# A recurrent three-layer kernel on one core: the RNN one step behind the first LSTM, its input products folded into the step, all products of x early and through DRAM

## The chip, the cores and the metric

The kernel runs on one core of a Trainium2 chip. The metric is the device time of one execution in microseconds. The kernel before takes 1492.48 us (median of three runs, 1491.23 to 1493.01).

## The reference

x is (8, 256, 256): 8 sequences, T = 256 tokens, D = 256. Four layers are added to it one after the other. L0 and L3 are LSTMs over the tokens, L1 is a plain RNN, L2 a mixture of four experts (two chosen per sequence, by a gate that reads the mean of all tokens) and a shared one. All start from `h0 = cond_1024`.

```python
def lstm(x, h0, Wx, Wh, b):              # L0 and L3
    xz = einsum('ntd,dk->ntk', x, Wx) + b
    z = xz_t + prev_h @ Wh               # (8, 1024)
    i, f, o = sigmoid(ai), sigmoid(af), sigmoid(ao); g = tanh(ag)
    next_c = f * prev_c + i * g
    next_h = o * tanh(next_c)
def rnn(x, h0, Wx, Wh, b):               # L1
    next_h = tanh(x_t @ Wx + b + prev_h @ Wh)
x = x + L0(x);  x = x + L1(x);  x = x + L2(x, cond);  x = x + L3(x)
```

So L1 at token t needs L0's token t. L2's experts need L1's tokens, but the gate needs all of them, and L3's first step needs the gate's weights: that is the one point where everything must be finished.

## The kernel before, in words

Every engine has one instruction stream, written out by Python loops; semaphores order the engines. The 256 LSTM steps of L0 are the units u = 0 to 255 of the program; then 33 units of drain; then the gate; then the 256 steps of L3 (units from SECOND = 289). A block is 32 steps.

**An LSTM step.** TensorE multiplies h (as two fp16 parts, h16) by Wh (as two fp16 parts, wh16, scaled by a power of two): 32 matmuls of 16 columns, the first 16 after half 0 of h, the rest after half 1 (`lstm_step`). They add onto x's part of z, which two identity matmuls (`lay_xz`) put into the banks z_half for 8 steps at once. VectorE sums the two parts (zs), ScalarE takes the tanh of the gates (cell), VectorE makes prod, cell and o_scaled, ScalarE tanh_c, VectorE h_seq and the two parts of h. That is one closed loop, once per step.

**The RNN** runs RNN_LAG = 33 steps behind. At the end of a block VectorE makes rnn_x = x + h for 32 tokens, TensorE multiplies it by Wx1 (`rnn_products`), ScalarE takes it out to rnn_xz, and in each step 8 matmuls (`rnn_step`) of rnn_h with Wh1 follow; VectorE scales and adds in two steps (`rnn_z`, `rnn_sum`), ScalarE takes tanh, VectorE splits it (`rnn_high`, `rnn_low`). After L0's last step the RNN has 33 steps of its own, the drain.

**Products of x.** In block n the 16 products of x by Wx for block n+1 (fp32, 256 columns, four "fills" of four) run at fixed slots; VectorE takes them to xz.

**Experts.** 576 up and 576 down products (fp32, 256 columns; each of them is two MATMUL records in the profile), in 36 runs of 32. A planner (`room`, `products_in`) deals them out to units: 3 per unit less what else TensorE has in it (ROOM_FIRST), and 4 less that in L3's steps (ROOM_SECOND), from the unit after a block's RNN is done. It puts 402 of them in L0's steps, 96 in the drain and 654 in L3's, where they end at step 201.

**Between.** The drain also splits L3_Wh into its parts (`in_drain`). Then come sums over tokens (`sum_span`), a chain of small VectorE instructions for the gate, the sum of block 0's experts (`combine`), the first 16 products of L3, and L3's first step.

SyncE issues all DMAs: weights of the experts at the start, and expert outputs to DRAM and back.

Of the kernel before, what the change touches and what calls it, by code (L numbers as in the profile page):

```python
# [37 lines left out]
P = 128  # L38
# [7 lines left out]
RNN_LAG = BLOCK + 1  # L46
# [3 lines left out]
PRODUCTS_SLOT = 9  # L50
# [6 lines left out]
ROOM_SECOND = 4  # L57
H_SCALE = 256.0
# [5 lines left out]
def cond_residual_kernel(nc, x, cond_1024, L0_Wx, L0_Wh, L0_b, L1_Wx, L1_Wh, L1_b, gate_w, gate_b, time_w, time_b,  # L64
# [12 lines left out]
    FILLS = HALVES * GATES // 2  # L77
    BANK = 2 * TOK
# [41 lines left out]
    UNITS = SECOND + T  # L120

    def other_products(u):
# [4 lines left out]
        if u < SECOND:  # L127
            return 4 * (u == DRAIN)
# [3 lines left out]
    def room(u):  # L132
        return max((ROOM_FIRST if u < SECOND else ROOM_SECOND) - other_products(u), 0)

# [47 lines left out]
    with ExitStack() as ctx:  # L182
# [13 lines left out]
        wx1 = sb("wx1", [P, HALVES, D])  # L196
        wh1 = sb("wh1", [P, HALVES, D])
        wh1_16 = sb("wh1_16", [P, PARTS, HALVES, D], F16)
# [3 lines left out]
        vec = sb("vec", [P, P])  # L202
        gate_w_sb = sb("gate_w_sb", [P, 3 * HALVES, E])
# [7 lines left out]
        w_max = sb("w_max", [P, 3])  # L211
        w_top = sb("w_top", [P, 3])
# [6 lines left out]
        ident_z = sb("ident_z", [P, 2, P])  # L219
# [3 lines left out]
        xT = sb("xT", [P, 2, BLOCK, HALVES, B])  # L223
        xz = sb("xz", [P, 2, HALVES, BLOCK, GATES, B])
# [9 lines left out]
        rnn_x = sb("rnn_x", [P, 2, BLOCK, HALVES, B])  # L234
        rnn_xz = sb("rnn_xz", [P, BLOCK, HALVES, B])
        rnn_h = sb("rnn_h", [P, 2, BLOCK, HALVES, B])
        rnn_h16 = sb("rnn_h16", [P, HALVES, PARTS, B], F16)
        first_rnn = sb("first_rnn", [P, COLS])
        first_h3 = sb("first_h3", [P, GATES * COLS])
        rnn_zt = sb("rnn_zt", [P, HALVES, B])  # L240
        rnn_zs = sb("rnn_zs", [P, HALVES, B])

        x1 = sb("x1", [P, T, HALVES, B])
        hid = sb("hid", [P, 4, BANK])
        y = sb("y", [P, NE, BLOCK, HALVES, B])

        sums = sb("sums", [P, 3, HALVES, B])
# [993 lines left out]
```

## Time and profile before

| | us |
|---|---|
| median of three runs | 1492.48 |
| profiled execution, its own time | 1491.57 |
| its span | 1489.8 |
| mean granted TensorE clock, share of full | 0.887 |
| TensorE matmul, busy | 1307.0 |
| VectorE, busy | 1153.3 |
| ScalarE, busy | 610.5 |

The span is what all rows below are counted in; the profiled execution's own time is 1.8 us more. A busy share of TensorE is not a share of its peak, as matmuls are pipelined and their ends modelled; where one instruction starts and where the next one starts says more. A clock of 1.00 is 2.4 GHz, 0.50 is 1.2 GHz.

### The profile page before, as it was taken

What the parts mean: (1) busy time and instruction counts of PE and PEld (TensorE: products, weight loads), DVE (VectorE), ACT (ScalarE), POOL (GpSimd) and SP (SyncE); (2) the same over time, 40 slices, a digit from 0 to 9 for tenths busy, and PEclk for the clock granted to TensorE, in tenths of its full rate; (3) what the DMA queues carried; (4) which work ended last, traced back from release to release, by engine and by line L of the source; (5) the groups of instructions that cost most, each with busy time, mean ns of one, the idle gap of its engine ahead of it and who ended that gap; (6) DMA issues with size and microseconds to landing.
All of it is one profiled execution on the core that took longest, in us unless ns stands there. A gap on an engine that the chain in (4) does not pass through costs nothing.

```text
span 1489.8 us, 56096 instructions
## 1 busy us (share of the span) xinstructions
PE 1307.0 (88%) x21727; PEld 1091.3 (73%) x21727; DVE 1153.3 (77%) x8539; ACT 610.5 (41%) x2695; POOL 1.9 (0%) x10
## 2 busy tenths in 40 slices
PE   4695789999999999998895999999999999995643
PEld 4474567777777777776664888888888888884443
DVE  3777888888888888878756777878787787878765
ACT  0333334444444444444331444444444444443332
POOL 0000000000000000000000000000000000000000
PEclk9555559999999999999997999999999999996655
DMA  8300000000000000000101001010100101010000
GB/s 273 132 2 9 2 3 3 17 10 17 10 17 10 17 10 9 4 10 10 37 15 57 24 9 52 16 38 23 38 23 10 51 16 52 9 52 16 9 2 9
DMA packets 24264, 41.93 MB, mean 28 GB/s; under 512 B 2664, under 2 KB 12476, under 8 KB 23996
## 3 DMA queue, kind: packets, MB, share of 16 engines
q1 hardware_dynamic: 23996, 38.34, 7.6%
q8 instruction: 170, 2.79, 0.8%
q14 instruction: 98, 0.80, 0.2%
HBM read 26.80 MB, written 11.53 MB: 26 GB/s over the span
## 4 chain that ended last, share of the span: by engine, by line
PE 76%; DVE 18%; issue 3%; ACT 3%; POOL 0%; DVEq 0%; POOLq 0%; ACTq 0%
PE z_half L466 32%; PE up L466 16%; PE down L466 15%; PE bulk L466 9%; DVE zs L902 3%; PE z_rnn L466 3%; DVE prod L908 2%; DVE h_seq L926 2%; DVE h L931 1%; DVE cell L914 1%; DVE rnn_zt L962 1%; ACT cell L736 1%; DVE rnn_zs L968 1%; DVE o_scaled L919 1%; ACT tanh_c L743 1%
## 5 line engine op out<-in xcount | busy, mean ns | idle before, releaser
L466 PEld LDWEIGHTS z_half<-h,wh 128*128 128x128 f16 x16384 | 471.5, 98 | 271.5 <-DVE h L931 232.1
L466 PE MATMUL z_half<-h,wh 128*128 128x16 f16 x16384 | 498.7, 171 | 129.4 <-DVE h L931 124.4
L736 ACT ACTIVATE cell<-zs 128x32 f32<-128x32 f32 x1024 | 220.0, 229 | 642.4 <-DVE zs L902 642.4
L902 DVE TENSOR_REDUCE zs<-z_half 128x32 f32<-128x64 f32 x1024 | 217.7, 224 | 206.5 <-PE z_half L466 198.4
L466 PE MATMUL up<-x,up_w 128*128 128x256 f32 x1152 | 309.2, 390 | 0.0
L466 PE MATMUL down<-hid,down_w 128*128 128x256 f32 x1152 | 309.0, 390 | 0.0
L743 ACT ACTIVATE tanh_c<-cell 128x8 f32<-128x8 f32 x1024 | 209.7, 205 | 102.3 <-DVE cell L914 69.8
L466 PEld LDWEIGHTS up<-x,up_w 128*128 128x128 f32 x1152 | 207.7, 190 | 22.6
L466 PEld LDWEIGHTS down<-hid,down_w 128*128 128x128 f32 x1152 | 207.1, 190 | 22.3
L908 DVE SCALAR_TENSOR_TENSOR prod<-cell 128x16 f32<-128x16 f32 x1024 | 174.0, 170 | 27.6 <-ACT cell L736 1.6
L931 DVE TENSOR_TENSOR h<-h_seq,h 128x8 f16<-128x8 f32 x1024 | 170.8, 167 | 21.5 <-DVE h L927 0.8
L914 DVE SCALAR_TENSOR_TENSOR cell<-prod 128x8 f32<-128x8 f32 x1024 | 168.3, 164 | 9.9
L926 DVE TENSOR_TENSOR h_seq<-o_scaled,tanh_c 128x8 f32<-128x8 f32 x1024 | 168.2, 164 | 3.1 <-ACT tanh_c L743 2.1
L919 DVE TENSOR_SCALAR o_scaled<-cell 128x8 f32<-128x8 f32 x1024 | 168.2, 164 | 0.0
L927 DVE TENSOR_TENSOR h<-o_scaled,tanh_c 128x8 f16<-128x8 f32 x1024 | 163.1, 159 | 1.7 <-issue 1.7
L768 ACT ACTIVATE hid<-up,vec 128x256 f32<-128x256 f32 x288 | 118.6, 462 | 0.0
L466 PE MATMUL bulk<-xT,wx 128*128 128x256 f32 x256 | 102.0, 497 | 1.2 <-DVE xT L986 1.2
L466 PE MATMUL bulk<-rnn_x,wx 128*128 128x256 f32 x320 | 92.8, 424 | 6.0 <-DVE rnn_x L361 5.7
L466 PE MATMUL z_rnn<-rnn_h,wh 128*128 128x16 f16 x2048 | 89.4, 170 | 8.0 <-DVE rnn_h L979 8.0
L749 ACT ACTIVATE rnn_h<-rnn_zs 128x16 f32<-128x16 f32 x256 | 55.2, 216 | 99.8 <-DVE rnn_zs L968 99.8
L466 PE MATMUL z_half<-xz,ident_z 128*128 128x256 f32 x256 | 80.1, 442 | 7.3 <-DVE xz L894 3.0
L466 PEld LDWEIGHTS z_rnn<-rnn_h,wh 128*128 128x128 f16 x2048 | 70.1, 97 | 17.7 <-DVE rnn_h L979 17.5
(107 smaller groups left out, 634.7 us busy)
## 6 DMA issues: line engine op xcount, KB each, us to landing
expert_out<-y SPq DMA_DIRECT2D x36, 256.0 KB, 2.0
wh<-expert_out SPq DMA_DIRECT2D x36, 256.0 KB, 4.9
up_w<-in_L_cond_ew_dram SPq DMA_DIRECT2D x4, 1024.0 KB, 13.0
down_w<-in_L_cond_ew_dram SPq DMA_DIRECT2D x4, 1024.0 KB, 12.1
wh<-in_L_cond_Wh_dram SPq DMA_DIRECT2D x2, 1024.0 KB, 6.0
x_rows<-in_x_dram SPq DMA_DIRECT2D x16, 128.0 KB
wx<-in_L_cond_Wx_dram SPq DMA_DIRECT2D x2, 1024.0 KB, 6.1
out_dram<-out_rows SPq DMA_DIRECT2D x16, 128.0 KB
```

Source lines behind the costliest of these rows:

```text
L466: return nc.tensor.matmul(out_ap, lhsT, rhs, start=start, stop=stop, skip_group_check=True)
L736: nc.scalar.activation(cell[:, m, 1:1 + GATES].rearrange("p g b -> p (g b)"), zs[:, m].rearrange("p g b -> p (g b)"), ACT.Tanh, scale=gate ...
L743: nc.scalar.activation(tanh_c[:, m], cell[:, m, 0], ACT.Tanh, scale=0.5).then_inc(cell_tanh, 1)
L749: nc.scalar.activation(rnn_h[:, parity, slot], rnn_zs[:], ACT.Tanh).then_inc(rnn_tanh, 1)
L768: last = nc.scalar.activation(hid[:, q % 4, j * TOK:(j + 1) * TOK], up_ps[q % 2][:, j * TOK:(j + 1) * TOK], ACT.Gelu_apprx_tanh, bias=bias)
L902: nc.vector.reduce_sum(zs[:, m], z_of(slot, m).rearrange("p g a b -> p g b a"), AX_X).then_inc(zs_ready, 1)
L908: nc.vector.scalar_tensor_tensor(prod[:, m], cell[:, m, 2:4], 1.0, cell[:, m, 0:2], ALU.add, ALU.mult).then_inc(prod_ready, 1)
L914: nc.vector.scalar_tensor_tensor(cell[:, m, 0], prod[:, m, 0], 0.5, prod[:, m, 1], ALU.mult, ALU.add).then_inc(cell_ready, 1)
L919: nc.vector.tensor_scalar(o_scaled[:, m], cell[:, m, GATES], 1.0, H_SCALE / 2, ALU.add, ALU.mult).then_inc(o_ready, 1)
L926: nc.vector.tensor_tensor(h_seq[:, slot, m], o_scaled[:, m], tanh_c[:, m], ALU.mult).then_inc(h_parts, 1)
L927: nc.vector.tensor_tensor(h16[:, m, 0], o_scaled[:, m], tanh_c[:, m], ALU.mult).then_inc(h_parts, 1)
L931: nc.vector.tensor_tensor(h16[:, m, 1], h_seq[:, slot, m], h16[:, m, 0], ALU.subtract).then_inc(h_ready, 1)
```

## The change

- **RNN_LAG is 1.** The RNN's step for token t stands in L0's step t+1. Its x part is x·Wx1 + b alone, and the part of h is added in the step: 8 more matmuls, of h16 by Wx1 (split into fp16 parts like Wh1, one scale for both). `rnn_z` is gone: `rnn_sum` is a reduction of two parts like zs, and ScalarE's tanh has the scale. An identity matmul of 128 columns lays the x part for 8 steps.
- **All products of x in the first 63 steps.** A planner (`place`, `early_in`) deals out 4+1 fills for each of the blocks 1 to 7 (140 products and 7 groups of transposes), up to 3 per step. ScalarE takes out fills 0, 2 and 4, VectorE 1 and 3. Blocks 2 to 7 are stored to DRAM (`store_fills`) and read back a block ahead (`load_xz`). Experts start after that (EARLY_END = 63); x itself goes into x1, and x1 is completed in place.
- **L3's weights are split in the last block** (`prepare_l3`), gate by gate, one small instruction per step, into the bytes of wh; the raw weights come through wx.
- The drain is one unit, with 8 expert products (ROOM_DRAIN). The planner has 490 products in L0's steps, 8 in that unit and 654 in L3's, ending at step 201 again.
- The sums over tokens are made piece by piece. Expert weights are loaded one by one in the first 30 steps. Block 0's expert outputs are read back into wh16's bytes, so only after L0's last product.

```diff
-RNN_LAG = BLOCK + 1
+RNN_LAG = 1
+ROOM_DRAIN = 8
...
             slot = u % BLOCK
-            return ((x_product_at(slot) is not None) + 2 * (slot % LAID == LAID - 1) + 2 * (slot == 2) +
-                    4 * (slot == 0 and u > 0))
+            return 2 * (slot % LAID == LAID - 1) + (slot % LAID == RNN_LAG) + 2 * (first_h3_at(u) is not None)
...
     def room(u):
+        if u == DRAIN:
+            return ROOM_DRAIN
         return max((ROOM_FIRST if u < SECOND else ROOM_SECOND) - other_products(u), 0)
...
+    for n in range(1, BLOCKS):
+        for fill in range(EARLY_FILLS):
+            if fill == 2 and n + 1 < BLOCKS:
+                xT_unit[n + 1] = place(2, ("x", n + 1, 0, 0))
...
+            for r in range(2 * HALVES):
+                fill_unit[n, fill] = place(1, ("fill", n, fill, r))
...
+            for j in range(2):
+                (dve_fills if fill in (1, 3) else act_fills)[fill_unit[n, fill] + 1 + j].append((n, fill, j))
+    EARLY_END = unit + 1
...
-        unit = max(unit, BLOCK * (c + 1) + RNN_LAG)
+        unit = max(unit, BLOCK * (c + 1) + RNN_LAG + 1, EARLY_END)
...
+            def load_xz(n):
+
+                for fill in range(EARLY_FILLS):
+                    sp.wait_ge(fill_stored[fill], 16 * (n - 1))
...
+                sp.dma_start(xz[:, n % 2].rearrange("p f t g b -> p (f t g b)"),
+                             xz_dram[n, :, 0:FILLS].rearrange("p f c -> p (f c)")).then_inc(xz_loaded, 16)
...
                 if n > 0:
                     sp.wait_ge(x2_op, combined_before(n))
+                else:
+
+                    sp.wait_ge(z_ready, HALVES * T)
...
                 for k in range(HALVES):
                     for m in range(HALVES):
                         for a in range(PARTS):
-                            last = mm(z1[:, m * PARTS * B:(m + 1) * PARTS * B], wh1_16[:, a, k, m * P:(m + 1) * P],
-                                      rnn_h16[:, k].rearrange("p a b -> p (a b)"), k == m == a == 0, k == a == 1)
+                            last = mm(z[:, m].rearrange("p a b -> p (a b)"), w1_16[:, a, 0, k, m * P:(m + 1) * P],
+                                      h16[:, k].rearrange("p a b -> p (a b)"), False, t == 0 and k == a == 1)
+                if t > 0:
+                    pe.wait_ge(rnn_h_ready, t)
+                    for k in range(HALVES):
+                        for m in range(HALVES):
+                            for a in range(PARTS):
+                                last = mm(z[:, m].rearrange("p a b -> p (a b)"),
+                                          w1_16[:, a, 1, k, m * P:(m + 1) * P],
+                                          rnn_h16[:, k].rearrange("p a b -> p (a b)"), False, k == a == 1)
...
+            def take_fill(n, fill, j):
+
+                bank = early_bank(n, fill) if n > 0 else bulk[fill % 2]
+                if j == 0:
+                    dve.wait_ge(fill_ps, EARLY_FILLS * n + fill + 1)
+                    if n > 2:
+                        dve.wait_ge(fill_stored[fill], 16 * (n - 2))
...
+            dve.wait_ge(scale_chain, done)
+            split_low(up_scale[:, 1:2], w1[:], w1_16[:]).then_inc(w1_split, 1)
...
+            end_x1(BLOCKS - 1, 1)
+            sum_piece(BLOCKS - 1, 1)
+            dve.wait_ge(sum_part, sum(len(parts) for parts in SUM_PIECES))
+            then(nc.vector.reduce_sum(sums[:].rearrange("p n h b -> p n (h b)"),
+                                      sum_parts[:].rearrange("p n i c -> p n c i"), AX_X))
```

How the instructions stand on the two engines that wait for each other (x16 and the like are counts; h is h16, wh is wh16, w_16 the split weights of L1).

TensorE, two steps of L0 in the middle of its blocks with expert products. Before:

```order
L466 MATMUL z_half<-h,wh 128x16 x32
L466 MATMUL z_rnn<-rnn_h,wh_16 128x16 x8
L466 MATMUL up<-x,up_w 128x256 x3
L466 MATMUL z_half<-h,wh 128x16 x32
L466 MATMUL z_rnn<-rnn_h,wh_16 128x16 x8
L466 MATMUL down<-hid,down_w 128x256 x3
```

and now:

```order
L564 MATMUL z_half<-h,wh 128x16 x32
L564 MATMUL z_rnn<-h,w_16 128x16 x8
L564 MATMUL z_rnn<-rnn_h,w_16 128x16 x8
L564 MATMUL down<-hid,down_w 128x256 x3
L564 MATMUL z_half<-h,wh 128x16 x32
L564 MATMUL z_rnn<-rnn_xz,ident_z 128x16x8
L564 MATMUL z_rnn<-h,w_16 128x16 x8
L564 MATMUL z_rnn<-rnn_h,w_16 128x16 x8
L564 MATMUL up<-x,up_w 128x256 x2
```

Each step has 16 small RNN matmuls where it had 8; once in 8 steps the laid x part takes the place of one expert product.

VectorE, one whole step of L0 with the RNN, from zs on. Before:

```order
L902 TENSOR_REDUCE zs<-z_half 128x32 x2
L962 SCALAR_TENSOR_TENSOR rnn_zt<-z_rnn,unscale,rnn_xz 128x16
L908 SCALAR_TENSOR_TENSOR prod<-cell 128x16
L968 SCALAR_TENSOR_TENSOR rnn_zs<-z_rnn,unscale,rnn_zt 128x16
L914 SCALAR_TENSOR_TENSOR cell<-prod 128x8
L908 SCALAR_TENSOR_TENSOR prod<-cell 128x16
L919 TENSOR_SCALAR o_scaled<-cell 128x8
L914 SCALAR_TENSOR_TENSOR cell<-prod 128x8
L919 TENSOR_SCALAR o_scaled<-cell 128x8
L926 TENSOR_TENSOR h_seq<-o_scaled,tanh_c 128x8
```

and now, up to the RNN's last instruction:

```order
L1057 SCALAR_TENSOR_TENSOR prod<-cell 128x16
L1068 TENSOR_SCALAR o_scaled<-cell 128x8
L1063 SCALAR_TENSOR_TENSOR cell<-prod 128x8
L1057 SCALAR_TENSOR_TENSOR prod<-cell 128x16
L1106 TENSOR_REDUCE rnn_zs<-z_rnn 128x16
L1063 SCALAR_TENSOR_TENSOR cell<-prod 128x8
L1075 TENSOR_TENSOR h_seq<-o_scaled,tanh_c 128x8
L1076 TENSOR_TENSOR h<-o_scaled,tanh_c 128x8
L1068 TENSOR_SCALAR o_scaled<-cell 128x8
L1080 TENSOR_TENSOR h<-h_seq,h 128x8
L1075 TENSOR_TENSOR h_seq<-o_scaled,tanh_c 128x8
L1076 TENSOR_TENSOR h<-o_scaled,tanh_c 128x8
```

The RNN had two instructions ahead of the first cell and now has one, behind the second prod. Behind the last row shown stand `rnn_high`, half 1's low part of h and `rnn_low`.

TensorE at the end of L0, from its last step to the gate, now. Before, 33 times `z_rnn<-rnn_h,wh_16 128x16 x8`, with 3 expert products behind each but the first, stand between that last step and the gate:

```order
L564 MATMUL z_half<-h,wh 128x16 x32
L564 MATMUL z_rnn<-h,w_16 128x16 x8
L564 MATMUL z_rnn<-rnn_h,w_16 128x16 x8
L564 MATMUL down<-hid,down_w 128x256
L564 MATMUL z_rnn<-h,w_16 128x16 x8
L564 MATMUL z_rnn<-rnn_h,w_16 128x16 x8
L564 MATMUL down<-hid,down_w 128x256 x2
L564 MATMUL up<-x,up_w 128x256 x4
L564 MATMUL down<-hid,down_w 128x256 x2
L564 MATMUL bulk<-gate_w_sb,gate_in 8x4 x6
```

One step of the RNN alone is left, and 8 expert products.

## Rows read from the trace of the kernel before

**Rows 1.** The page: the span.

```profile
span 1489.8 us, 56096 instructions
```

**Rows 2.** Windows by stretch, for zs alone (stretch, its length, busy us (x count), clock, DMA share, GB/s): L0 to its step 64, L0 from there, L3 to the experts' end.

```profile
34.20:215.80 181.60, 27.55 (x128) 27.91 (x128) 0.51 0.11 37
215.80:718.70 502.90, 80.59 (x382) 81.57 (x382) 0.99 0.04 12
812.70:1338.00 525.30, 85.16 (x402) 85.87 (x402) 1.00 0.09 29
```

**Rows 3.** Timeline of TensorE in a step of L3 (start us, length us, engine, line, operation).

```profile
1000.31 0.95 PE L466 MATMUL z_half<-h,wh 128*128 128x16 f16 x32
1001.11 1.54 PE L466 MATMUL up<-x,up_w 128*128 128x256 f32 x6
1002.92 0.95 PE L466 MATMUL z_half<-h,wh 128*128 128x16 f16 x32
```

**Rows 4.** Timeline of TensorE in a step of L0, and the weight load that begins the next.

```profile
441.63 0.96 PE L466 MATMUL z_half<-h,wh 128*128 128x16 f16 x32
442.45 0.35 PE L466 MATMUL z_rnn<-rnn_h,wh 128*128 128x16 f16 x8
442.65 0.68 PE L466 MATMUL bulk<-xT,wx 128*128 128x256 f32 x2
444.22 0.87 PEld L466 LDWEIGHTS z_half<-h,wh 128*128 128x128 f16 x32 [0.43 <-DVE h L931]
```

**Rows 5.** Timeline of VectorE in the same step.

```profile
442.43 0.42 DVE L902 TENSOR_REDUCE zs<-z_half 128x32 f32<-128x64 f32 x2 [0.49 <-PE z_half L466]
443.72 0.17 DVE L926 TENSOR_TENSOR h_seq<-o_scaled,tanh_c 128x8 f32<-128x8 f32 x1
```

**Rows 6.** Timeline of VectorE and TensorE in a step of L3 with neither RNN nor experts.

```profile
1341.91 0.42 DVE L902 TENSOR_REDUCE zs<-z_half 128x32 f32<-128x64 f32 x2 [0.49 <-PE z_half L466]
1343.08 0.16 DVE L926 TENSOR_TENSOR h_seq<-o_scaled,tanh_c 128x8 f32<-128x8 f32 x1
1343.71 0.17 DVE L931 TENSOR_TENSOR h<-h_seq,h 128x8 f16<-128x8 f32 x1
1343.58 0.96 PE L466 MATMUL z_half<-h,wh 128*128 128x16 f16 x32 [1.51 <-DVE h L931]
```

**Rows 7.** Timeline of TensorE at the lower clock.

```profile
179.28 1.02 PE L466 MATMUL z_half<-h,wh 128*128 128x16 f16 x32 [1.43 <-DVE h L931]
216.15 2.98 PE L466 MATMUL bulk<-rnn_x,wx 128*128 128x256 f32 x8
```

**Rows 8.** Windows of 2 us where the clock rises.

```profile
216.00:218.00 2.00, 2.00 (x17) 1.64 (x14) 2.00 (x19) 0.97 (x5) 0.00 (x0) 0.50 0.00 0
218.00:220.00 2.00, 2.00 (x46) 1.80 (x44) 0.60 (x4) 0.83 (x2) 0.00 (x0) 0.95 0.00 0
```

**Rows 9.** Timeline of VectorE from L0's last zs through the drain to L3's first zs.

```profile
718.81 0.42 DVE L902 TENSOR_REDUCE zs<-z_half 128x32 f32<-128x64 f32 x2 [0.49 <-PE z_half L466]
783.09 0.42 DVE L1044 TENSOR_TENSOR x<-rnn_x,rnn_h 128x256 f32<-128x256 f32 x1
786.02 0.17 DVE L1114 TENSOR_TENSOR gate_in<-sums 128x16 f32<-128x16 f32 x1
812.75 0.42 DVE L902 TENSOR_REDUCE zs<-z_half 128x32 f32<-128x64 f32 x2 [1.78 <-PE z_half L466]
```

**Rows 10.** Groups of instructions by line and shape (count, busy us, mean ns, idle before).

```profile
L466 PEld LDWEIGHTS z_rnn<-rnn_h,wh 128*128 128x128 f16 x2048 | 70.1, 97 | 17.7 <-DVE rnn_h L979 17.5
L1052 DVE TENSOR_REDUCE sums<-x 128x16 f32<-128x1360 f32 x2 | 4.9, 2440 | 0.0
L998 DVE TENSOR_SCALAR xz<-bulk,vec 128x256 f32<-128x256 f32 x128 | 60.5, 478 | 14.3 <-PE bulk L466 14.3
```

**Rows 11.** The page: DMA issues (count, KB each, median us from issue to landing).

```profile
wh<-expert_out SPq DMA_DIRECT2D x36, 256.0 KB, 4.9
up_w<-in_L_cond_ew_dram SPq DMA_DIRECT2D x4, 1024.0 KB, 13.0
```

More of the change, by code:

```diff
@@ L991, in take_xz @@
             def take_xz(n, fill, parity, bias, gates=(0, 1)):
-                m, gate = fill // 2, 2 * (fill % 2)
                 if 0 in gates:
@@ L996, in take_xz @@
                 for j in gates:
-                    half = (None, ALU.add) if gate + j == 0 else (0.5, ALU.add, ALU.mult)
-                    last = nc.vector.tensor_scalar(
-                        xz[:, parity, m, :, gate + j, :],
-                        bulk[fill % 2][:, j * TOK:(j + 1) * TOK].rearrange("p (t b) -> p t b", b=B),
-                        column(bias, HALVES * GATE_COLUMN[gate + j] + m), *half)
+                    last = take_gate(bulk[fill % 2], xz[:, parity, fill], fill, j, bias)
                 if 1 in gates:
@@ new lines, in _, with piece, start_x1 @@
+            power_3 = []
+            def piece(c, half):
+                a = half * HALF_BLOCK
+                return slice(a, a + HALF_BLOCK), slice(c * BLOCK + a, c * BLOCK + a + HALF_BLOCK)
+            flat = "p t h b -> p (t h b)"
+            def start_x1(c, half):
+                of_block, tokens = piece(c, half)
+                dve.wait_ge(h_parts, PARTS * HALVES * tokens.stop)
+                nc.vector.scalar_tensor_tensor(x1[:, tokens].rearrange(flat), h_seq[:, of_block].rearrange(flat),
+                                               1 / H_SCALE, x1[:, tokens].rearrange(flat), ALU.mult,
+                                               ALU.add).then_inc(x1_part, 1)
@@ new lines, in end_x1, with sum_piece @@
+            def end_x1(c, half):
+                of_block, tokens = piece(c, half)
+                dve.wait_ge(x1_part, 2 * c + half + 1)
+                dve.wait_ge(rnn_tanh, tokens.stop)
+                nc.vector.tensor_tensor(x1[:, tokens].rearrange(flat), x1[:, tokens].rearrange(flat),
+                                        rnn_h[:, c % 2, of_block].rearrange(flat), ALU.add).then_inc(x1_ready, 1)
+            def sum_piece(c, half):
+                p = 2 * c + half
+                dve.wait_ge(x1_ready, p + 1)
+                for n, i, a, b_ in SUM_PIECES[p]:
+                    nc.vector.reduce_sum(sum_parts[:, n, i], x1[:, a:b_].rearrange("p t h b -> p (h b) t"),
+                                         AX_X).then_inc(sum_part, 1)
@@ L1106, in _ @@
-                if not lstm:
-                    in_drain(s - T)
-            dve.wait_ge(x1_ready, 2 * BLOCKS)
-            then(sum_span(2))
+                    nc.vector.tensor_copy(first_h3[:], bulk[1][:, 0:GATES * COLS]).then_inc(h0_added, 1)
+                for n_x, k in xT_in[s]:
+                    take_xT(n_x, k, up_ps[0])
+                for fill in dve_fills[s]:
+                    take_fill(*fill)
+                if lstm and slot == HALF_BLOCK:
+                    start_x1(n, 0)
```

648 lines of the change are left out of this document (371 added, 277 removed).

## The prediction

> **What bounds the kernel now.** I read the span first [rows 1], then the windows of the vector sums zs, of which there are two in a step, so that their count gives the steps in a stretch [rows 2], and then single steps in the timeline. The reader is to see three kinds of step.
>
> L0's first 64 steps take 181.6 us, 2.84 each, at a clock of 0.51 (1.2 GHz). The other 191 steps of L0 take 502.9 us, 2.63 each, at full clock. L3's 201 steps with experts take 525.3 us, 2.61 each [rows 2].
>
> In L3, TensorE is the bound. The 32 LSTM matmuls occupy it from 1000.31 to 1001.11, 0.80 us, and 8 records of experts, which are 4 products, until 1002.92, 1.81 us; then the next step begins with no idle time [rows 3]. So a product costs 0.45 us and the step is 0.80 + 1.81 = 2.61.
>
> In L0 the closed loop is the bound. TensorE has 0.80 of LSTM, 0.20 of RNN (442.45 to 442.65) and 3 products, 1.36: 2.36 us, yet the step is 2.59 (441.63 to 444.22), and the next weight load was released by VectorE's low part of h after 0.43 us without work [rows 4]. VectorE reaches h_seq 1.29 us after zs, and TensorE starts 0.50 after that [rows 4, 5]. Without the RNN the same way takes 1.17, and again 0.50 [rows 6]. So the RNN's two instructions ahead of the first cell lengthen the loop by 0.12: 0.80 + 1.29 + 0.50 = 2.59 against 0.80 + 1.17 + 0.50 = 2.47.
>
> Between L0's last zs and L3's first lie 93.9 us: the rest of the step and 32 steps of the RNN alone until 783.09, the last sums until 786.02, and 26.7 us of gate, block 0's experts, first products and first step until 812.75 [rows 9].
>
> **The change part by part.**
>
> *The drain.* It goes, but for one RNN step. From L0's last zs: half 1's low part of h comes at 1.80, as in a step of L3 [rows 6], and TensorE sees it 0.2 later, at 2.0; 16 RNN matmuls, 0.40, and their latency give rnn_sum at 2.6; tanh and the wait on it, 0.5; x1 for 16 tokens 0.42 [rows 9]; the sum of 16 tokens by 16 columns at the rate of the long sum (2440 ns for 1360 elements a partition [rows 10]) 0.46; one sum over the 18 parts, about 0.6 by the same rate. That is 4.8, say 5.0. The 26.7 us behind it stay. The stretch goes from 93.9 to 31.7: **-62.2**. TensorE's 8 expert products there are 3.6 us, from 2.5 until about 6.1, and the gate's matmuls wait for the sums, at 5.0, and for eight small VectorE instructions behind them (0.17 long each [rows 9], more with their waits), so until 6.5: hidden. The experts' outputs of block 0 are now read only from L0's last z on; a read takes 4.9 us to land [rows 11], and the first is wanted behind the gate, some way into the 26.7 us: hidden; bounds 0 and +5.
>
> *L0's steps at full clock.* TensorE has 0.80 + 0.40 (16 RNN matmuls at the 0.025 of the 8 in rows 4) + 1.36, and 0.02 for the passage from small to large ones (three products after small ones, by rows 3 less one product): 2.58. Where the laid x part takes a product's place it has less, 2.4. The loop: rnn_sum, in place of two instructions, stands behind the second prod, in a gap in which VectorE waited for it; the first cell is then as early as without the RNN, and half 0's part of h with it: 2.47. For rnn_sum no row exists; the nearest are 224 ns for the zs sum (rows 5: two in 0.42) and 0, if it fits into the gap whole. Between these I take 0.2, which the gap before the second cell swallows but for 0.02. rnn_high now stands ahead of half 1's low part and waits for a tanh that ScalarE does after both of the cell's; by the steps above it comes at 1.70 after zs and the low part at 1.80, and TensorE wants half 1 at 1.67 + 0.40 = 2.07, against 1.80 + 0.2. It just fits. So TensorE becomes the bound at 2.58 and the loop has 0.1 to spare. From step 64 that is 191 x 2.58 = 492.8. On top of it come things that stick out: VectorE's tail has about 0.5 idle [rows 5] in which a fill of 0.48 [rows 10] or a piece of x1 of 0.42 [rows 9] fits; the chains of the last block's split do not, at 3 us over all; small stalls, 2 us. 498 against 502.9: **-5**. The work that leaves (16 products of x per block, the long sums, one block-long rnn_x) is in that difference.
>
> *The first 64 steps.* Now full of products. At the lower clock the LSTM's 32 matmuls are seen 1.02 long, 0.07 more than at full clock [rows 3, 7], and the RNN's would gain as little; a record of 256 columns I take at twice its 0.226, 0.45, a bound from above, since 8 of them from 216.15 on, with the clock rising in their midst, took 2.98 [rows 7]. A step of 3 products would be 0.87 + 0.42 + 2.7 = 4.0, TensorE busy throughout. Under just such a load the clock went from 0.50 to 0.95 within a few us, where the experts start now [rows 8]. I take the rise to come with the first full steps, 3 and 4, at a cost of 3 us, and the clock to stay, as it does in L0 from there on. 64 x 2.58 + 3 = 168 against 181.6: **-13.5**. Bounds: 64 x 2.47 = 158, and for no rise 4.0 for 60 steps, 250.
>
> *Through DRAM.* 30 stores of 256 KB and 12 reads, by SyncE, off every engine's way. A transfer of that size lands in 4.9 us, a weight matrix in a burst in 13.0 [rows 11]; a fill's buffer is used again after some 8 steps, 21 us. SyncE's waits stand a block ahead of what they serve. 0, bounds 0 and +20.
>
> *The start.* VectorE has another maximum and two splits of 1024 elements, and takes fills between; the maximum lies in a wait for TensorE. One low split moves behind the LSTM's start. +0.5, bounds -1 and +4.
>
> *L3's steps.* The same 654 products, the same end at step 201, the same bound of 2.61: 0.
>
> Sum: 1489.8 - 62.2 - 5 - 13.5 + 0.5 = 1409.6 us of span. The execution's own time is 1.8 more, and the median of the runs 0.9 above that execution: **1412 us**.
>
> **A rule against it.** The RNN's weight loads last 97 ns each by the profile [rows 10], yet 8 of them with their matmuls pass in 0.20 us [rows 4]: they overlap, and the sum above goes by that. The Trainium skill (TensorE: Matmul & The Clock Gate, section "LDWEIGHTS (loading the stationary operand)") prices a load of P columns at P / 1.2 ns, 107 ns for 128. An estimate by that page, if the 8 new pairs of a step each cost a load: 0.86 - 0.20 more per step, 255 x 0.66 = 168 us, and 1580 in all.
>
> **The rivals.**
> - *The RNN gets into the loop.* For it: rnn_high ahead of the low part of h has 0.05 to spare by my own count, and rnn_sum stands before the second cell. Against it: TensorE's bound covers 0.1. At 0.1 to 0.15 more per step over 255 steps: +25 to +38, 1437 to 1450. 12 in 100.
> - *The steps are shorter than TensorE's sum.* One step in eight has only 2.4 us of it, and the passage may be free: 2.50 per step, 255 x -0.08 = -20, 1392. 9 in 100.
> - *The clock does not rise, or falls again, in the first 63 steps.* For it: it stood at 0.51 there [rows 2]. Against it: rows 8. 250 in place of 168: 1494, no change; with a late or a partial rise 1480. 2 in 100.
> - *Weight loads in a row do not overlap*: by the rows they add 97 ns each, 8 x 0.097 - 0.20 = +0.58 for each of 255 steps, +147: 1559. 1 in 100.
> - *The other side, in the first 63 steps:* stores of fills queue behind ten expert matrices that SyncE issues one every three steps. A fill that waits for its buffer stops VectorE or ScalarE, and with it the loop. It decides once a store takes longer than the 21 us until its buffer's reuse; there are 5 blocks that reuse, so to eat 80 us each must lose 16, at 37 us to land. 13.0 in the burst of rows 11 speaks against it. At 40 us: 1412 + 95 = 1507, slower. 1 in 100.
>
> That the change does not do what it says can only mean the drain; the order shows one RNN step there.
>
> **How the numbers follow.** The forecast has 75 in 100. Its own terms reach from -8 (step) to +20 (DRAM, start, stalls), so 1404 to 1432. To keep 8 in 10 the range goes on to most of the first rival and part of the second: 1396 to 1440. What a measurement can tell from no change is 0.2%, 3 us. Faster: the forecast, the first two rivals and half of the third, 0.97; no change: the other half, 0.01; slower: the last two, 0.02.
>
> **What would show it.** From L0's last zs to L3's first 31.7 us. Steps of 2.58 from step 5 or so on, at clock 1.00, with no idle time of TensorE before the next LSTM matmuls; L0's first 64 steps in 168, the other 191 in 498. L3 unchanged at 525 for 201 steps. The forecast is wrong if TensorE idles before z_half in most steps with VectorE's h as the releaser (first rival), if the clock row shows 0.5 beyond step 6, or if zs or a fill waits for a DMA.

## The result and the profile after

The changed kernel takes **1413.65 us** (median of four runs, 1413.50 to 1417.43) against 1492.74 for the kernel before, run beside it (four runs): a ratio of 0.9473, 95% interval 0.9462 to 0.9485. The forecast was 1412, its range 1396 to 1440. The profiled execution is the slowest of the four, 1417.43, with the span below.

The page of the kernel after: its span and three of its DMA issues (count, KB each, median us from issue to landing).

```profile
span 1415.7 us, 60184 instructions
...
x_products<-y SPq DMA_DIRECT2D x30, 256.0 KB, 2.5
wh<-expert_out SPq DMA_DIRECT2D x28, 256.0 KB, 5.7
xz<-x_products SPq DMA_DIRECT2D x6, 1024.0 KB, 4.9
```

Windows of the kernel after (stretch, its length, busy us (x count) of PE, PEld, DVE, ACT and POOL, clock, DMA share, GB/s): L0 to its step 64; the next 159 steps; L0's last 32; the stretch to L3's first zs.

```profile
36.30:205.60 169.30, 162.54 (x3412) 141.51 (x3409) 149.36 (x1137) 75.35 (x360) 0.00 (x0) 0.98 0.38 127
205.70:616.30 410.60, 410.43 (x8591) 368.94 (x8588) 336.43 (x2734) 200.24 (x928) 0.00 (x0) 1.00 0.09 30
616.30:706.00 89.70, 89.26 (x1739) 78.86 (x1736) 75.77 (x581) 37.68 (x180) 0.35 (x1) 0.85 0.06 21
705.90:737.60 31.70, 18.10 (x145) 14.60 (x142) 18.35 (x73) 5.71 (x14) 0.00 (x0) 0.78 0.21 67
```

Beside the kernel before (us; zs to zs, "before" from [rows 2, 9] and the same zs in its trace, the span's start as zero):

| | before | forecast | after |
|---|---|---|---|
| L0's first zs | 34.3 | 34.8 | 36.4 |
| steps 0 to 64 | 181.6 | 168 | 169.3 |
| steps 64 to 255 | 502.9 | 498 | 500.3 |
| of these, the first 159 | 418.0 | 410.2 | 410.6 |
| of these, the last 32 | 84.9 | 87.6 | 89.6 |
| last zs of L0 to first of L3 | 93.9 | 31.7 | 31.7 |
| from there to the end | 677.1 | 677.1 | 678.0 |

(The forecast's 498 was 191 x 2.58 and 5 us of stalls and split chains; I put all 5 in the last 32.) The gain is the drain, 62.2 us of 74; the first 64 steps give 12.3, the rest of L0 2.6. That rest does not come from shorter plain steps: the median of the 159 is 2.59 before and after. Twenty steps with a laid x part are now 2.50, and 7 steps are longer than 2.65 where 27 were. The forecast's span of 1409.6 became 1415.7 by +1.6 at the start, +1.3, +2.3 and +0.9.

A step in the middle of L0 is what the prediction said. Timeline of TensorE's matmuls and of three rows of VectorE there (start us, length us, engine, line, operation):

```profile
440.58 0.42 DVE L1051 TENSOR_REDUCE zs<-z_half 128x32 f32<-128x64 f32 x2 [0.45 <-PE z_half L564]
...
440.60 0.35 PE L564 MATMUL z_rnn<-h,w 128*128 128x16 f16 x8
440.80 0.34 PE L564 MATMUL z_rnn<-rnn_h,w 128*128 128x16 f16 x8
441.00 1.54 PE L564 MATMUL down<-hid,down_w 128*128 128x256 f32 x6
...
441.75 0.17 DVE L1075 TENSOR_TENSOR h_seq<-o_scaled,tanh_c 128x8 f32<-128x8 f32 x1
...
442.38 0.95 PE L564 MATMUL z_half<-h,wh 128*128 128x16 f16 x32
...
443.17 0.43 DVE L1051 TENSOR_REDUCE zs<-z_half 128x32 f32<-128x64 f32 x2 [0.44 <-PE z_half L564]
```

From zs to zs it takes 2.59. VectorE reaches h_seq 1.17 after zs, as in L3's bare step [rows 6], and not 1.29. The 16 RNN matmuls pass in 0.40 (440.60 to 441.00), and z_half shows no idle time ahead of it. Over the 159 middle steps the weight loads of z_half wait for VectorE's h 26 times, for 6.1 us in all; before it was 157 times, for 71.8. This is also where the rule on weight loads is decided: 16 of them with their matmuls take 0.025 each. The Trainium skill (TensorE: Matmul & The Clock Gate, section "LDWEIGHTS (loading the stationary operand)") would have each load cost about 107 ns; in this step that time does not appear. The same page's section "Wait — 56ns, not 53.3ns?" states that matmuls never start less than about 25 ns apart, however few their columns; with that the trace agrees.

### The profile page after: what moved, and what is told of

Same layout as the page of the kernel before. It is cut to its first block, busy times and chain, and to the rows that moved or that the text cites. A ratio compares the mean times of both kernels' runs of the same rounds, so it can differ in the third digit from the quotient of the medians.

```text
span 1415.7 us, 60184 instructions
## 1 busy us (share of the span) xinstructions
PE 1308.6 (92%) x23831; PEld 1155.2 (82%) x23831; DVE 1139.9 (81%) x8294; ACT 616.8 (44%) x2723; POOL 1.9 (0%) x10
## 4 chain that ended last, share of the span: by engine, by line
PE 85%; DVE 9%; ACT 3%; issue 2%; POOL 0%; DVEq 0%; POOLq 0%
PE z_half L564 32%; PE up L564 19%; PE down L564 19%; PE bulk L564 7%; PE z_rnn L564 7%; DVE zs L1051 1%; ACT cell L853 1%; DVE h_seq L1075 1%; ACT tanh_c L860 1%; DVE prod L1057 1%; DVE o_scaled L1068 1%; DVE h L1080 1%; DVE cell L1063 1%; DVE h L1076 1%; DVE rnn_h L426 0%
## 5 line engine op out<-in xcount | busy, mean ns | idle before, releaser
L564 PEld LDWEIGHTS z_half<-h,wh 128*128 128x128 f16 x16384 | 483.2, 97 | 159.1 <-DVE h L1080 96.1
L860 ACT ACTIVATE tanh_c<-cell 128x8 f32<-128x8 f32 x1024 | 214.9, 210 | 164.9 <-DVE cell L1063 125.5
L1075 DVE TENSOR_TENSOR h_seq<-o_scaled,tanh_c 128x8 f32<-128x8 f32 x1024 | 171.4, 167 | 2.4 <-issue 1.7
L1068 DVE TENSOR_SCALAR o_scaled<-cell 128x8 f32<-128x8 f32 x1024 | 169.3, 165 | 0.2
L564 PE MATMUL bulk<-x,wx 128*128 128x256 f32 x400 | 116.0, 422 | 6.9 <-DVE x L424 5.7
L564 PE MATMUL z_rnn<-h,w 128*128 128x16 f16 x2048 | 88.8, 170 | 1.1 <-DVE h L1080 1.1
L564 PE MATMUL z_rnn<-rnn_h,w 128*128 128x16 f16 x2040 | 88.3, 169 | 0.0
L564 PEld LDWEIGHTS bulk<-x,wx 128*128 128x128 f32 x400 | 75.4, 205 | 15.6 <-issue 7.3
L564 PE MATMUL z_half<-xz,ident_z 128*128 128x256 f32 x256 | 73.1, 412 | 3.1 <-DVE zs L1051 1.7
L564 PEld LDWEIGHTS z_rnn<-h,w 128*128 128x128 f16 x2048 | 72.4, 96 | 1.9 <-issue 1.5
```

The lines of the kernel that those rows point to most:

```text
L564: return nc.tensor.matmul(out_ap, lhsT, rhs, start=start, stop=stop, skip_group_check=True)
L860: nc.scalar.activation(tanh_c[:, m], cell[:, m, 0], ACT.Tanh, scale=0.5).then_inc(cell_tanh, 1)
L1068: nc.vector.tensor_scalar(o_scaled[:, m], cell[:, m, GATES], 1.0, H_SCALE / 2, ALU.add, ALU.mult).then_inc(o_ready, 1)
L1075: nc.vector.tensor_tensor(h_seq[:, slot, m], o_scaled[:, m], tanh_c[:, m], ALU.mult).then_inc(h_parts, 1)
```

## The experiments

Three questions: is the step in L0 really TensorE's, with the loop just behind it; what made the first 64 steps faster; and where did the microseconds over the forecast go. Steps are counted from L0's first. The runs are called e1 (the order alone), e2 (without the new products), e5 (`rnn_high` behind), e6 (small transfers), e4 (unread products in the kernel before), e3 and e9 (the last block), e7 (the tail), and e8 and e10 (all together).

### One part alone: the order of the step

The kernel before, with VectorE and ScalarE doing the step's work in the order of the change (the lag of 33, `rnn_z` and all else kept). This moves the RNN's instructions, and also the LSTM's own output gate:

```diff
                 if s < T:
                     lstm_gates(s)
+                    lstm_cell(s)
                 r = rnn_at(s)
                 if r is not None:
                     rnn_step(*r)
-                if s < T:
-                    lstm_cell(s)
...
                 gate_products(step, 0)
-                if rnn is not None:
-                    rnn_sum(*rnn)
+                output_gate(0)
                 new_cell(step, 0)
                 gate_products(step, 1)
-                output_gate(0)
+                if rnn is not None:
+                    rnn_sum(*rnn)
                 new_cell(step, 1)
-                output_gate(1)
                 h_high(step, slot, 0)
-                if rnn is not None:
-                    rnn_high(*rnn)
+                output_gate(1)
                 h_low(step, slot, 0)
                 h_high(step, slot, 1)
                 if rnn is not None:
-                    rnn_low(*rnn)
+                    rnn_high(*rnn)
                 h_low(step, slot, 1)
+                if rnn is not None:
+                    rnn_low(*rnn)
```

> The kernel before, with the order of VectorE's and ScalarE's step of the change and nothing else: rnn_sum behind the second prod, rnn_high and rnn_low around half 1's low part, ScalarE's RNN tanh behind both of the cell's. Theory (L0's steps before were bound by the loop, lengthened 0.12 us by the RNN's instructions; TensorE has 2.36 in them): steps of L0 at full clock go from 2.59 to about 2.50 (rnn_z still costs 0.03), the steps with RNN at the lower clock from 2.66 to about 2.55; together about 20 us less than before, 1472. Rival (the order matters little, and it is TensorE or fixed waits that set 2.59): within 4 us of before.

Measured: 1483.21 us (1479.31 to 1483.57), ratio to before 0.9923 (0.9903 to 0.9944). Steps went from 2.59 to 2.52 at full clock. Two starts of zs in its timeline, with the weight load's wait between them:

```profile
441.22 0.42 DVE L901 TENSOR_REDUCE zs<-z_half 128x32 f32<-128x64 f32 x2
...
442.91 0.90 PEld L466 LDWEIGHTS z_half<-h,wh 128*128 128x128 f16 x32 [0.34 <-DVE h L930]
...
443.74 0.42 DVE L901 TENSOR_REDUCE zs<-z_half 128x32 f32<-128x64 f32 x2
```

TensorE still waits for VectorE's h, 0.34 us instead of 0.43 [rows 4]. So the loop was the bound before, and the order shortens it, but by 0.07 a step, where this run was expected to give 0.09 and the prediction had 0.12 without any RNN in the way. The 159 middle steps took 408.9, 9.1 less; the first 64 gave 2.9, the last 32 nothing: 9.9 in all by the medians, half of the 20 expected.

Part of what is missing is the LSTM's own new order. It stands in L3's steps too, where there is no RNN. Timeline of VectorE in a step of L3 with neither RNN nor experts, at full clock; before:

```profile
1339.44 0.43 DVE L902 TENSOR_REDUCE zs<-z_half 128x32 f32<-128x64 f32 x2 [0.64 <-PE z_half L466]
1341.91 0.42 DVE L902 TENSOR_REDUCE zs<-z_half 128x32 f32<-128x64 f32 x2 [0.49 <-PE z_half L466]
```

and in the changed kernel:

```profile
1264.59 0.42 DVE L1051 TENSOR_REDUCE zs<-z_half 128x32 f32<-128x64 f32 x2 [0.57 <-PE z_half L564]
1267.09 0.42 DVE L1051 TENSOR_REDUCE zs<-z_half 128x32 f32<-128x64 f32 x2 [0.45 <-PE z_half L564]
1268.96 0.17 DVE L1080 TENSOR_TENSOR h<-h_seq,h 128x8 f16<-128x8 f32 x1
```

The bare step went from 2.47 to 2.50 (2.50 in this run too), and half 1's low part of h now comes 1.87 after zs where it came after 1.80 [rows 6].

### The change without the new products

The changed kernel without the RNN's 8 matmuls of h by Wx1 for t > 0 (the x part of L1 then lacks L0's output):

```diff
-                for k in range(HALVES):
+                for k in range(HALVES if t == 0 else 0):
```

> The changed kernel without the 8 matmuls of h by Wx1 in each step after the first (so the RNN's x part lacks h, and all behind it computes something else). Theory (TensorE is the bound of L0's steps at 2.58; without these matmuls it has 2.38 and the loop's 2.47 to 2.50 takes over): about 0.09 less in each of the 220 or so steps that are full, 20 us less than the change, 1394. Rival (the RNN's instructions or waits in the loop set 2.58): within 4 us of the change.

Measured: 1402.75 us (1401.77 to 1404.16), ratio 0.9391 (0.9375 to 0.9407); 10.9 under the changed kernel. Its steps are a flat 2.50, and TensorE waits again: 161 times in the 159 middle steps, for 53.8 us. Timeline of TensorE, two starts in a row:

```profile
440.70 0.90 PEld L564 LDWEIGHTS z_half<-h,wh 128*128 128x128 f16 x32 [0.31 <-DVE h L1080]
...
443.20 0.39 PEld L564 LDWEIGHTS z_half<-h,wh 128*128 128x128 f16 x13 [0.31 <-DVE h L1080]
```

Taking away 0.20 us of TensorE shortens the plain step by 0.09: TensorE is the bound at 2.59, and the loop lies at 2.50, not at 2.47. That is the 2.50 of the bare step above, so the RNN in its new place adds nothing to the loop. The expectation of 0.09 less in a plain step came true; that of 20 us in all did not, because fewer steps gain. The middle 159 gave 10.5 (a laid step was at 2.50 already), the last 32 2.5, and the first 64 only 1.4: VectorE's long steps there stay, and one step went from 2.86 to 3.79 as the clock fell in it.

### rnn_high behind the low part

The first rival said that `rnn_high`, ahead of half 1's low part of h, might hold up the LSTM. Here it stands behind:

```diff
-                if rnn is not None:
-                    rnn_high(*rnn)
                 h_low(step, slot, 1)
                 if rnn is not None:
+                    rnn_high(*rnn)
                     rnn_low(*rnn)
```

> The changed kernel with rnn_high behind half 1's low part of h in place of ahead of it. Theory (rnn_high's wait for ScalarE's RNN tanh is hidden, as TensorE is the bound by 0.08): within 3 us of the change. Rival (the RNN holds half 1's part back and sets part of the step): at 0.05 us or more per step over 255 steps, 13 us or more less than the change.

Measured: 1424.02 us (1422.38 to 1426.76), ratio 0.9536 (0.9521 to 0.9551): **10.4 us slower** than the changed kernel, against both theories. Plain steps stayed at 2.59; those in which VectorE also takes out a fill went to 2.65. Timeline of VectorE in such a step, here:

```profile
201.74 0.16 DVE L1076 TENSOR_TENSOR h<-o_scaled,tanh_c 128x8 f16<-128x8 f32 x1
201.94 0.17 DVE L1080 TENSOR_TENSOR h<-h_seq,h 128x8 f16<-128x8 f32 x1
202.02 0.17 DVE L1111 TENSOR_SCALAR rnn_h<-rnn_h 128x16 f16<-128x16 f32 x1
202.22 0.18 DVE L1116 SCALAR_TENSOR_TENSOR rnn_h<-rnn_h 128x16 f16<-128x16 f32 x1
202.31 0.48 DVE L1131 TENSOR_SCALAR y<-up,vec 128x256 f32<-128x256 f32 x1
202.71 0.35 DVE L1051 TENSOR_REDUCE zs<-z_half 128x32 f32<-128x64 f32 x2
```

and in the changed kernel:

```profile
199.70 0.16 DVE L1076 TENSOR_TENSOR h<-o_scaled,tanh_c 128x8 f16<-128x8 f32 x1
199.78 0.17 DVE L1112 TENSOR_SCALAR rnn_h<-rnn_h 128x16 f16<-128x16 f32 x1
199.90 0.17 DVE L1080 TENSOR_TENSOR h<-h_seq,h 128x8 f16<-128x8 f32 x1
199.98 0.17 DVE L1117 SCALAR_TENSOR_TENSOR rnn_h<-rnn_h 128x16 f16<-128x16 f32 x1
200.08 0.48 DVE L1132 TENSOR_SCALAR y<-bulk,vec 128x256 f32<-128x256 f32 x1
200.60 0.42 DVE L1051 TENSOR_REDUCE zs<-z_half 128x32 f32<-128x64 f32 x2
```

An instruction that needs the one just ahead of it starts 0.20 behind it (201.74 to 201.94, 202.02 to 202.22); one that doesn't, 0.08. With the two pairs interleaved, the four start within 0.28 us (199.70 to 199.98); one pair after the other they need 0.48. The fill then begins at 202.31, and the next zs comes straight behind it, 0.40 later: VectorE has become the bound. In the changed kernel it is 0.52 later, and zs waited for TensorE. So `rnn_high` costs nothing where it stands: it fills a wait that the low part has anyway. By stretch the version lost 6.2 us in the first 64 steps (175.5), 1.7 in the last 32 (91.3) and 1.0 in the 159 between (411.6). About 2 of the 6.2 are two falls of the clock, at steps 42 (3.76 where the change has 2.86) and 63 (3.84 where it has 2.59); behind each, too, TensorE had waited for VectorE's h.

### The path through DRAM

The changed kernel with all stores and reads of the x products cut to 8 columns (so most of xz isn't what it should be):

```diff
...
-                        sp.dma_start(xz_dram[n, :, fill], y[:, fill].rearrange("p t h b -> p (t h b)")
+                        sp.dma_start(xz_dram[n, :, fill, 0:8], y[:, fill].rearrange("p t h b -> p (t h b)")[:, 0:8]
                                      ).then_inc(fill_stored[fill], 16)
...
```

> The changed kernel with the stores of x's products and the reads of them cut to 8 columns (4 KB in place of 256 KB or 1 MB), every wait kept; L0's and L1's blocks 2 to 7 so compute with stale products. Theory (the way through DRAM is hidden): within 3 us of the change. Rival (stores that wait behind the experts' matrices, or reads that disturb the engines, cost some us in the first 63 steps): 5 us or more less.

Measured: 1413.68 us (1412.50 to 1419.20), ratio 0.9483 (0.9462 to 0.9503): no difference, and the first 64 steps take 169.3 here too. The stores, 2.5 us to land by the page above, and reads, 4.9, here took 1.5 and 1.7, and that changed nothing: they are hidden. This run leaves the experts' matrices as they are, so it doesn't test a queue behind them; the trace of the change does. Its slowest store landed after 4.6 us, far from the 21 that the last rival needed, and in L0 no wait above 0.15 us of VectorE, ScalarE or TensorE ends with a DMA. That rival is out.

### Work that nobody reads, for the clock

The kernel before, with products of an identity by wx into a free bank, so that each of the first 64 steps has three:

```diff
                 expert_products(s)
+                if s < 2 * BLOCK:
+                    for _ in range(3 - min(other_products(s), 3)):
+                        mm(up_ps[1][:, 0:TOK], ident[:], wx[:, 0, 0:TOK], True, True)
```

> The kernel before with products added that nobody reads (identity by 256 columns of wx, fp32), so that each of L0's first 64 steps has three on TensorE as the steps with experts have. Theory (the first 64 steps were slow from the lower clock, which rises once TensorE is full): the clock goes to 1.00 within the first 10 steps or so, and these 64 steps take about 168 us in place of 181.6, 13 less, although TensorE has more than a hundred products more. Rival (the clock stays, or falls back): a step of 3 products at the lower clock is about 4.0 us, and the stretch takes 230 to 250 us, 50 to 70 more.

Measured: 1482.50 us (1480.69 to 1486.63), ratio 0.9931 (0.9908 to 0.9954): 137 products more, and 10.6 us less than the 1493.09 of the kernel before, run beside it. Window of its first 64 steps (columns as in the windows above):

```profile
32.20:204.00 171.80, 163.22 (x2732) 132.61 (x2730) 137.75 (x1058) 58.36 (x289) 0.70 (x2) 0.97 0.12 40
```

171.8 us at a clock of 0.97, where the kernel before had 181.6 at 0.51 [rows 2]. That is 9.8 of the 12.3 that the change wins in these 64 steps: most of it comes with TensorE's clock at 2.4 GHz, and products that nobody reads bring it as well as useful ones. The step's new order alone gave 2.9 there, at the lower clock.

### The last block

In the change's profile the clock fell in L0's last 32 steps. Window of the kernel after in that stretch:

```profile
629.60:648.00 18.40, 18.40 (x301) 16.33 (x298) 13.79 (x102) 6.33 (x31) 0.00 (x0) 0.50 0.05 16
```

and what TensorE does in it, by its timeline: its last wait ahead of the fall, then one of the slow steps:

```profile
626.01 0.99 PE L564 MATMUL z_half<-h,wh 128*128 128x16 f16 x32 [0.34 <-DVE h L1080]
...
633.24 1.00 PE L564 MATMUL bulk<-vec,wx 128*128 128x8 f32 x4
634.10 1.20 PE L564 MATMUL up<-x,up_w 128*128 128x256 f32 x2
635.09 1.05 PE L564 MATMUL z_half<-h,wh 128*128 128x16 f16 x32
```

The clock fell at 627.7, 1.7 us after a wait of TensorE of 0.34 for VectorE's h, and came back at 655.0. In the window TensorE is busy by the record 18.40 of 18.40 us, yet at 1.2 GHz: steps of 3.17. The planner counts a first_h pair (8 columns wide, two products for each gate and half) as two products in 8 steps in a row, so one expert product is left beside it. Two ways to thin this out. First, one such pair in every third step:

```diff
-        n = s - L3_STEP - 2
-        return n if 0 <= n < GATES * HALVES else None
+        n, r = divmod(s - L3_STEP - 2, 3)
+        return n if 0 <= n < GATES * HALVES and r == 0 else None
...
-                if s == L3_STEP + 12:
+                if s == L3_STEP + 25:
```

> The changed kernel with L3's product of h0 by Wh (8 pairs of small fp32 matmuls of 8 columns) dealt out to every third step of the last block in place of 8 steps in a row. In the change's profile the clock fell to 0.50 at that place for some 27 us, with steps of 3.17 to 4.03. Theory (8 steps in a row of small matmuls in place of two of the three experts' products let the clock fall, and the lower clock makes the long steps): the clock stays at 1.00 and the change gains 7 to 9 us, to about 1406. Rival (the small matmuls themselves and VectorE's reductions of wx in the same steps cost the time): the same work costs the same, within 2 us of the change.

Measured: 1413.41 us (1410.65 to 1414.65), ratio 0.9457 (0.9439 to 0.9475), not to be told from the change; the 7 to 9 us expected did not come. In the profile the last 32 steps took 86.1 instead of 89.6; the clock still fell, in three short stretches. Second, the pair counted as one product, with two expert products beside it:

```diff
-            return 2 * (slot % LAID == LAID - 1) + (slot % LAID == RNN_LAG) + 2 * (first_h3_at(u) is not None)
+            return 2 * (slot % LAID == LAID - 1) + (slot % LAID == RNN_LAG) + (first_h3_at(u) is not None)
```

> The changed kernel with h0's product left in 8 steps in a row, but counted as one product by the planner and not two, so that two experts' products stand beside each pair (8 experts' products more in L0's steps). At full clock TensorE then has about 2.6 us in these steps. Theory (it is the thin work of these steps that lets the clock fall for 27 us, not VectorE's reductions): the clock holds or falls for a few us only, and the last 32 steps of L0 take 84 us or less in place of 87.0: about 3 us less than the change. Rival (the clock falls as before; steps of 3.17 become 4.0 with one more product at the lower clock): 5 us or more above the change.

Window of its last 32 steps:

```profile
612.00:695.70 83.70, 83.60 (x1756) 74.73 (x1753) 75.41 (x581) 38.84 (x184) 0.35 (x1) 1.00 0.07 22
```

The clock held at 1.00, and the 32 steps took 83.6 us, 6.0 less, with more work in them. (The 87.0 in the expectation is 31 steps; all 32 are the 89.6 of the table.) The profile of e10 below, with the same edit, shows 83.6 and 1.00 as well, and the five profiles that have the change's plan here all show a fall of 24 to 27 us. So that this plan loses the clock and the denser one keeps it is shown more than once. What in it does so is not: in the five, TensorE had waited 0.34 to 0.54 us for VectorE's h within the 4 us before the fall, and in the two denser ones it has no idle time above 0.1 us in these steps, so thin work and short waits come and go together. The median, 1413.10 us (1408.74 to 1423.50; ratio 0.9480, 0.9442 to 0.9519), doesn't show the gain: the four runs lie 15 us apart. What it is worth over many runs stays open.

### The tail of L3, and all together

The changed kernel with unread products from L3's step 205 on, where the experts have ended:

```diff
                 expert_products(SECOND + s)
+                if s >= 205:
+                    for _ in range(3 - min(other_products(SECOND + s), 3)):
+                        mm(z1[:, 0:TOK], ident[:], wx[:, 0, 0:TOK], True, True)
```

> The changed kernel with up to 3 products a step that nobody reads in L3's last 51 steps, where the profile shows a clock of 0.50 to 0.73, steps of 2.52 and of 3.23 wherever x's part is laid. Theory (the lower clock costs 0.04 in a plain step and 0.65 in a step with a lay, and full steps hold the clock up): clock 1.00 to the end, steps of 2.47 to 2.50 and 2.6, 5 to 7 us less than the change, 1407. Rival (more work on TensorE is more time, or the clock falls in spite of it): no gain, or up to 5 us more.

Windows from step 205 to the end, of the kernel after:

```profile
1274.90:1415.70 140.80, 73.15 (x1668) 61.94 (x1665) 104.77 (x737) 44.62 (x206) 0.00 (x0) 0.55 0.02 6
```

and of this one:

```profile
1275.50:1413.90 138.40, 120.98 (x1885) 93.40 (x1881) 103.95 (x737) 43.86 (x206) 0.00 (x0) 0.89 0.02 6
```

1411.46 us (1411.20 to 1415.67), ratio 0.9455 (0.9440 to 0.9469). Expected were 5 to 7 us. The clock came up from 0.55 to 0.89, for 2.4 us only: a bare step takes 2.56 at the lower clock and 2.50 at the higher, since the loop is its bound. A laid step gains more (step 207: 3.19 to 2.56), but the first step with unread products, 205, took 3.55 instead of 2.56. By the medians it is 2.2 us under the change, and the intervals of the two ratios overlap. Two versions combine these edits. One has the spread pairs, the tail and 8 unread products ahead of L3's first products of x (e8), the other the pair counted as one, the tail and the 8 (e10):

```diff
             pe.wait_ge(wx_in, 32)
+            for _ in range(8):
+                mm(z1[:, 0:TOK], ident[:], wx[:, 0, 0:TOK], True, True)
             pe.wait_ge(x2_op, combined_before(1))
```

> The changed kernel with the two edits of the runs before this one that hold the clock (h0's product spread, dummies in L3's tail) and 8 more dummies on TensorE between the gate's last matmul and L3's first 16 products. In the change's profile those 16 begin after 6 us without work at the lower clock and take 9.7 us, where 16 at full clock take 7.2. Theory: the gap from L0's last zs to L3's first goes from 31.7 to about 29, the tail gains 5 to 7, the spread 0 to 4: 1402 to 1406. Rival (dummies delay what stands behind them): the gap is 31.7 or longer, and the whole is not below the run with the tail alone.

> The same with the dummies of the tail and of the gate's end. Theory: as the run with all three edits, 1404 to 1408, with the weight in place of the spread. Rival: the fall of the clock in the last block makes it 5 us or more worse than that run.

Measured: 1407.05 us (1404.04 to 1412.15), ratio 0.9433 (0.9413 to 0.9454), and 1407.77 (1406.94 to 1409.91), ratio 0.9425 (0.9409 to 0.9441). Both are faster than the change, by 6.6 and 5.9 us, and their intervals lie below its own; they can't be told apart. By stretch, in their profiles: L0's last 32 steps 3.2 and 6.0 us shorter than the change's, the stretch behind them 29.1 and 31.0 instead of 31.7, the tail 1.8 and 1.6 shorter; e10 lost 3.2 in the first 64 steps. Both also began earlier, by 3.1 and 4.9 us, which is no work of these edits (last section).

## Why the prediction was right

The mechanism is as forecast: the drain is gone, TensorE is the bound of L0's plain steps, and the clock rises early. That the total is only 1.7 us off is in part luck. The profiled span is 6.1 us above the forecast's; the median of the runs then lies 3.8 below the profiled execution, where the forecast had put it 0.9 above. The start alone can make that difference: e6, with the same stretches to 0.1 us, began 4.8 earlier and has a span of 1410.7.

*The drain* (-62.2): right, and by its own steps; four other profiles with the same code there lie between 31.7 and 32.0. From L0's last zs at 705.98, in the timeline of VectorE after:

```profile
705.98 0.42 DVE L1051 TENSOR_REDUCE zs<-z_half 128x32 f32<-128x64 f32 x2 [0.44 <-PE z_half L564]
707.86 0.17 DVE L1080 TENSOR_TENSOR h<-h_seq,h 128x8 f16<-128x8 f32 x1
708.76 0.19 DVE L1106 TENSOR_REDUCE rnn_zs<-z_rnn 128x16 f32<-128x32 f32 x1 [0.30 <-PE z_rnn L564]
709.30 0.42 DVE L1241 TENSOR_TENSOR x<-x,rnn_h 128x256 f32<-128x256 f32 x1 [0.35 <-ACT rnn_h L866]
709.76 0.59 DVE L1249 TENSOR_REDUCE sum_parts<-x 128x16 f32<-128x256 f32 x1
710.39 0.64 DVE L1286 TENSOR_REDUCE sums<-sum_parts 128x48 f32<-128x288 f32 x1
```

The low part of h at 1.88 (forecast 1.80; 0.07 of the difference is the LSTM's new order), rnn_sum at 2.78 (2.6), the sums done at 5.05 (5.0). A piece of the sum took 0.63 where I had 0.46; it is the rounding up of 4.8 to 5.0 that covers this and the later rnn_sum. The 8 expert products were hidden, by little: the gate's matmuls begin 0.57 behind them. Timeline of TensorE:

```profile
712.85 0.29 PE L564 MATMUL bulk<-gate_w_sb,gate_in 128*8 128x4 f32 x6 [0.57 <-DVE silu L1298]
```

*L0's steps* (-5, measured -2.6): 2.59 for 2.58, for the stated reason, which taking TensorE's 8 products away confirmed. The margin was a little less than I had: the loop's floor is 2.50, not 2.47, so 0.09 to spare and not 0.1. The step that missed this is "the first cell is then as early as without the RNN": half 0 is, but the LSTM's own instructions changed order too, and that costs 0.03 even without the RNN. The last block was mis-sized. I priced its split chains at 3 us; with the clock held they cost 1 at most (83.6 for 32 steps, 2.61 each), but the clock's fall cost 6.0. What stood in the forecast as "the clock to stay, as it does in L0 from there on" was wrong for this one stretch. It is 2 us of the total.

*The first 64 steps* (-13.5): 169.3 against 168, two errors that nearly cancel. The clock rose with the first full step, step 3, whose z_half matmuls start 4.00 apart, at about 1.4 us and not 3. On the other side VectorE's tail holds one extra, not two. Its timeline at step 16, whose zs come 3.18 apart:

```profile
81.48 0.58 DVE L1124 COPY x<-up 128x256 f32<-128x256 f32 x1
81.91 0.46 DVE L1132 TENSOR_SCALAR y<-down,vec 128x256 f32<-128x256 f32 x1
82.29 0.41 DVE L1232 SCALAR_TENSOR_TENSOR x<-h_seq,x 128x256 f32<-128x256 f32 x1
```

Transposed x, a fill and a piece of x1 stand in a row, 1.1 us where I had allowed 0.5. About a dozen steps are 2.8 to 3.2 for this, 4 us together.

*DRAM* (0): right. *L3* (0): the steps with experts are unchanged (526.7 us for 201 before, 526.9 now); behind them, in its bare steps, the change takes 0.8 us more (140.8 for 140.0), as the loop's 0.03 would have it, though this is within what other profiles show (140.5 to 142.1). *The start* (+0.5): 36.4 instead of 34.8, but the same code starts anywhere between 31.5 and 37.2 (below), so this says nothing on the term. *The rivals:* the RNN in the loop, the likeliest, is refuted three times: by steps of 2.59 without idle time, by the loop's floor of 2.50, the same with the RNN and without, and by `rnn_high` behind the low part, which is slower. "Shorter steps" had its part right that the laid step is 2.50, one in eight; the passage is not free. Of "falls again" the change's profile shows nothing between step 3 and step 64, but e2, e5, e7 and e10 each have one to three such steps there, at 0.3 to 1.6 us each: the rival's mechanism exists, at a few us and not at 82.

## What to carry to other kernels

Where two closed chains share an engine, put the second's small instructions into the first's dependency waits: interleaved, VectorE's two high and low parts took 0.28 us, one after the other 0.48, and nothing waits for that until there is a third job behind them. When TensorE is only just slower than the loop, a change should be costed by both lengths of the step, since each gain stops at the other (0.20 us of matmuls taken away gave 0.09). Moving a chain's own instructions to make room for another can lengthen the first: compare a step in which the second is absent (here 2.47 to 2.50). And work moved into an idle stretch can make it faster: check the granted clock before you spread work thinly.

## What was not expected of the hardware

- The clock fell to 0.50 behind a wait of TensorE of 0.34 us and stayed there for 27 us; in the 18.40 us looked at above TensorE shows busy throughout. Being busy by the record did not bring it back; with more expert products beside the 8-column ones it never fell, in the two profiles that have them (e9, e10). The Trainium skill (TensorE: Matmul & The Clock Gate, section "What's actually happening") says that the slow clock is the default state and that activity releases it. The rise in step 3 agrees; in the last block 18.40 us without idle time did not release it.
- It also fell elsewhere, in one profile and not in another with the same code. Step 42 takes 2.86 us at 1.00 in the change and 4.00 at 0.57 in e10, with the same two waits of TensorE ahead of it (0.14 and 0.31 us). Four steps earlier in e10 TensorE stopped for 0.74 us within a group of matmuls, with no releaser, and what followed ran slow. Timeline of TensorE there:

```profile
132.81 0.27 PE L564 MATMUL z_rnn<-h,w 128*128 128x16 f16 x5
133.82 0.23 PE L564 MATMUL z_rnn<-h,w 128*128 128x16 f16 x3 [0.74 <-issue]
...
134.11 2.20 PE L564 MATMUL bulk<-x,wx 128*128 128x256 f32 x6
```

  Six records took 2.20 us where they take 1.54 elsewhere, and the step 4.18. In the 6 us before it, from 126 to 132, the DMA engines moved 288 GB/s. Whether that stopped it wasn't tried.
- L0's first zs came at 31.5 to 37.2 us in the nine profiles of kernels with the change's start. That is about as much as the last versions gain, so single profiles are compared here by stretch and not by span.
